# One-hot chunks of two tables in one instruction, a ring of eight, and group products on two column tiles

## The chip, the cores and the metric

The kernel runs on one core of a Trainium2 chip. The metric is the device time of one execution in microseconds, here the median of several runs. The engines named below are TensorE (PE, with its weight loads as PEld), VectorE (DVE), ScalarE (ACT), GpSimd (POOL) and SyncE (SP), which only issues transfers.

## What is computed

A recommendation tower over 2048 samples. For each sample, one row of 128 numbers is taken from each of 26 tables (`e`), the dot products of all pairs of these rows and of each row with the sample's dense features are formed, and three dense layers follow.

```
e     = stack([tbl_t[ids[:, t]] for t in range(26)], axis=1)       # 2048 x 26 x 128
sd    = einsum('bfd,bd->bf', e, dense)                             # each row with the dense features
ss    = einsum('bfd,bgd->bfg', e, e)                               # all pairs of rows
z     = concatenate([dense, sd, ss[:, iu, ju]], axis=1)            # upper triangle
h     = concatenate([z, dense], axis=1)
h     = relu(h @ W_top1 + b_top1);  h = relu(h @ W_top2 + b_top2)  # 512, 256
y     = h @ W_top3
```

One table has 125000 rows, eight have 12500, and the others 1250 or 1000.

## The kernel before

The batch is cut into 8 halves of 256 samples (`HALF`), each of two tiles of 128 (`t` = 0, 1). Rows come into the kernel in two ways. From 16 tables (18 in half 0) GpSimd gathers them, one indirect transfer of 128 rows for a table and a tile; TensorE turns these blocks so that the 128 numbers of a row lie across partitions (`turn`, lines 456 to 466), and ScalarE or VectorE copies them from PSUM into `embT` (`turn_copy`). From eight tables of 1000 rows (`HOT`) and two of 1250 (`BIG`, not in half 0), rows are looked up by TensorE: a table lies in SBUF as 8 or 10 chunks of 125 rows, each split into a high and a low part, and for each chunk VectorE makes a one-hot matrix (`one_hots`, line 867: is the id equal to this row's number?), 125 rows by 256 samples. A chunk then takes two products, high and low, that add up in PSUM (`hot` and `look_up`, lines 428 to 448). Two tables share a bank of PSUM, and ScalarE copies it into `embT` (`hot_out`).

A half has 84 chunks (64 in half 0). `onehot` is a ring of 22 chunks (`RING`); VectorE writes a slot again once the table that it belonged to is done (`hot_done`, counted in tables), and TensorE starts a table once its last chunk is there (`onehot_ready`, also in tables). 22 chunks of the next half are made ahead, in gaps of the half before (`one_hots_ahead`); the other 62 follow in `one_hots_rest` at the start of `half(k)`.

The group products (`gram`, lines 468 to 487) take four samples at a time: their weights, 32 columns of `embT` each, go to four column tiles of the array, and each tile multiplies 26 columns of its own sample. A sample has 27 slots in `embT`, the first for the dense features. A bank of PSUM holds 8 groups of four, a tile has four such banks. VectorE copies the lower 64 partitions of a bank to `dots`, ScalarE the upper 64 (`dots_out`). These products are fp32, and each appears as two instructions in the trace.

The order of each engine's work is written out by hand. In `half(k)`, TensorE does the look-ups, the transposes of tile 0 with layer 2 of two halves back, the products of tile 0, layer 3, the transposes of tile 1 with layer 1 of the half before, and the products of tile 1. SP's queue spills `dots` to HBM and fetches the pairs back in another order for layer 1 (`spill_dots`, `fetch_pairs`), and loads ids and dense features for later halves; each wait on SP holds back all that is queued behind it. At the start it also loads the tables and weights, each of which waits for one of three staging buffers (`load_job`), while ScalarE and VectorE split them into high and low parts (`split`). GpSimd gathers tile by tile and waits before each for an index copy that VectorE makes (`stage_next`) when the transposes of that tile in the half before are done.

Of the kernel before, what the change touches and what calls it, by code (L numbers as in the profile page):

```python
# [26 lines left out]
JT = TILE // SPG  # L27
# [30 lines left out]
CHUNKS = [HOT_CH] * NH + [BIG_CH] * NB  # L58
LOOKED = (8, 10, 10, 10, 10, 10, 10, 10)
RING = 22  # L60
EARLY = 3
# [25 lines left out]
def chunks_before(k, i=0):  # L87
    return sum(sum(CHUNKS[:n]) for n in LOOKED[:k]) + sum(CHUNKS[:i])


def table_of(chunk):

    k = max(i for i in range(NHALF) if chunks_before(i) <= chunk)
    return tables_before(k) + max(i for i in range(LOOKED[k]) if chunks_before(k, i) <= chunk)
# [60 lines left out]
def build(nc, ids_tiles, ids_hot, dense_t, tables, w1_dense, w1_pairs, b1, w2, b2, w3, spill, y):  # L155
# [4 lines left out]
    with ctx:  # L160
# [12 lines left out]
        embT = sb("embT", [D, 2, JT * SPG * SLOTS + 6])  # L173
        onehot = sb("onehot", [128, RING, HALF], f32r)
# [68 lines left out]

        DOTS_PS = [hot_ps + dots_ps] * (2 * NHALF - 1) + [dots_ps + turn_ps]
# [3 lines left out]
        def rows(slot, first, count):  # L248
            v = embT[:, slot, 0:JT * SPG * SLOTS].rearrange("d (j s r) -> d j s r", j=JT, s=SPG)
            return v[:, :, :, first:first + count]  # L250

        def dots_part(t, b, side):

            at = t * JT + GPB * b
            return dots[64 * side:64 * side + 64, :, at:at + GPB]

        def dots_bank(tile, b, side):
            v = DOTS_PS[tile][b % 4][64 * side:64 * side + 64, 0:GPB * 32].rearrange("p (g c) -> p c g", g=GPB)
            return v[:, 0:COLS, :]
# [13 lines left out]
        NEEDS = [*range(NH), BIG_A, BIG_B1]  # L273
# [15 lines left out]
        def _(sp):  # L289
            def load_cast(part, half, first=0):  # L290

                a, b = (first * HALF, EARLY * HALF) if part == 0 else (EARLY * HALF, (NH + NB) * HALF)
                src = ids_hot[bass.ds(half, 1), a:b]
                sp.dma_start(ids_cast[:, a:b], bass.AP(src.tensor, src.offset, [[0, 128], [1, b - a]]))\
                  .then_inc(s_cast[part], 16)
# [14 lines left out]
            def load_job(j):  # L310
# [17 lines left out]
            sp.dma_start(ids_cast[:, 0:HALF], bass.AP(ids_hot.tensor, ids_hot.offset, [[0, 128], [1, HALF]]))\  # L328
              .then_inc(s_cast_first, 16)
# [8 lines left out]
            load_job(5)  # L338
            load_job(6)
            sp.dma_start(ids_sb[:, 0:2 * NHALF, :], ids_tiles).then_inc(s_ids, 16)  # L340
# [35 lines left out]
            def load_next(k):  # L376
# [50 lines left out]
        def _(pe):  # L427
            def hot(k, i):

                j = i // 2  # L430
                if i % 2 == 0 and j >= 2:
                    pe.wait_ge(hot_in, 1 + copies_before(k) + j - 1)
                if k and i in (0, 2):
                    pe.wait_ge(dots_v, 2 * GB * k - 3 + j)
                    pe.wait_ge(dots_a, 2 * GB * k - 3 + j)
                if k == 0 or (k == 1 and i >= NH):
                    pe.wait_ge(split_lo, NEEDS[i] + 1)
                pe.wait_ge(onehot_ready, tables_before(k) + i + 1)
                out = hot_ps[j % 2][:, (i % 2) * HALF:(i % 2 + 1) * HALF]
                high, low = (hot_hi[:, i, :], hot_lo[:, i, :]) if i < NH else (big_hi[:, i - NH, :], big_lo[:, i - NH, :])  # L440
                look_up(out, high, low, chunks_before(k, i), CHUNKS[i]).then_inc(hot_done, 1)

            def look_up(out, high, low, at, count):
                for c in range(count):
                    for side, part in enumerate((high, low)):
                        mm = nc.tensor.matmul(out, part[:, c * D:(c + 1) * D], onehot[0:HOT_K, (at + c) % RING, :],  # L446
                                              start=(c == 0 and side == 0), stop=(c == count - 1 and side == 1))
                return mm
# [19 lines left out]
            def gram(k, t):  # L468
# [6 lines left out]
                pe.wait_ge(hot_in, 1 + copies_before(k + 1))  # L475
                for b in range(GB):
# [118 lines left out]
            def first_half():  # L595
                parts = (0, 2), (2, 4), (4, GR)
                for n in range(LOOKED[0]):
                    hot(0, n)
                    if 0 <= n - 4 < len(parts):
                        turn(0, 0, *parts[n - 4], opening=True)  # L600
# [489 lines left out]
```

## Time and profile before

| | |
|---|---|
| median of 3 runs | 430.66 us (428.28 to 434.24) |
| the profiled execution | 431.27 us, of which 429.5 us are the span of the core |
| mean granted clock of TensorE | 0.956 |
| TensorE busy (weight loads) | 350.8 us, 82% (328.6 us, 77%) |
| VectorE busy | 276.4 us, 64% |
| GpSimd busy | 256.9 us, 60% |
| ScalarE busy | 144.6 us, 34% |

Busy time is the time in which at least one instruction of an engine runs; instructions of one engine overlap, so the mean duration of one is longer than its distance to the next. Where a row gives several instructions, the distance is the row's time less the duration of the last one, divided by one less than their number.

### The profile page before, as it was taken

What the parts mean: (1) busy time and instruction counts of PE and PEld (TensorE: products, weight loads), DVE (VectorE), ACT (ScalarE), POOL (GpSimd) and SP (SyncE); (2) the same over time, 40 slices, a digit from 0 to 9 for tenths busy, and PEclk for the clock granted to TensorE, in tenths of its full rate; (3) what the DMA queues carried; (4) which work ended last, traced back from release to release, by engine and by line L of the source; (5) the groups of instructions that cost most, each with busy time, mean ns of one, the idle gap of its engine ahead of it and who ended that gap; (6) DMA issues with size and microseconds to landing.
All of it is one profiled execution on the core that took longest, in us unless ns stands there. A gap on an engine that the chain in (4) does not pass through costs nothing.

```text
span 429.5 us, 14700 instructions
## 1 busy us (share of the span) xinstructions
PE 350.8 (82%) x6325; PEld 328.6 (77%) x6325; DVE 276.4 (64%) x859; ACT 144.6 (34%) x319; POOL 256.9 (60%) x268
## 2 busy tenths in 40 slices
PE   0667477878898798898898798988997898987977
PEld 0566277768788798788787698887997798887877
DVE  4997578963399436976299523985399544962223
ACT  2245332152322433234420624125511533124442
POOL 6777777777772577707776477715777477730000
PEclk9999888997899989999999988999999998999989
DMA  7977557342274024421274122631273323640000
GB/s 206 264 195 229 150 184 169 88 137 55 54 184 133 27 57 120 131 102 48 52 184 129 48 57 63 169 128 36 52 170 87 109 52 77 170 125 5 13 5 1
DMA packets 39245, 45.75 MB, mean 107 GB/s; under 512 B 26348, under 2 KB 30725, under 8 KB 39181
## 3 DMA queue, kind: packets, MB, share of 16 engines
q1 hardware_dynamic: 30861, 27.76, 23.1%
q0 software_dynamic: 8320, 17.06, 15.0%
q8 instruction: 50, 0.82, 0.8%
q14 instruction: 14, 0.11, 0.1%
HBM read 39.94 MB, written 4.85 MB: 104 GB/s over the span
## 4 chain that ended last, share of the span: by engine, by line
PE 45%; DVE 32%; issue 9%; POOL 8%; DMA 3%; ACT 2%; DVEq 0%; POOLq 0%
DVE onehot L877 31%; PE misc_ps L528 14%; PE hot_ps L446 9%; POOL emb L415 8%; PE turn_ps L464 6%; PE dots_ps L484 6%; PE hot_ps L484 5%; PE misc_ps L583 2%; DMA ids_cast<-ids_hot 2%; ACT embT L712 2%; DMA emb<-tbl,index 1%; PE hot_ps L528 1%; PE turn_ps L528 1%; PE turn_ps L506 0%; DMA index<-ids_tiles 0%
## 5 line engine op out<-in xcount | busy, mean ns | idle before, releaser
L415 POOL DMA_INDIRECT emb<-tbl,index x260 | 256.1, 985 | 122.6 <-issue 76.9
L877 DVE TENSOR_SCALAR onehot<-ids_cast,row_id 125x256 fp32r<-125x256 int32 x652 | 201.8, 380 | 22.5 <-PE hot_ps L446 15.5
L446 PE MATMUL hot_ps<-onehot,hot_hi 125*128 125x256 f32 x512 | 134.4, 299 | 26.8 <-DVE hot_lo L850 17.1
L446 PE MATMUL hot_ps<-onehot,hot_lo 125*128 125x256 f32 x512 | 129.8, 291 | 1.2 <-issue 1.2
L446 PEld LDWEIGHTS hot_ps<-onehot,hot_hi 125*128 125x128 f32 x512 | 102.4, 200 | 34.6 <-issue 21.1
L446 PEld LDWEIGHTS hot_ps<-onehot,hot_lo 125*128 125x128 f32 x512 | 102.5, 200 | 0.3 <-issue 0.3
L712 ACT ACTIVATE embT<-hot_ps 128x256 f32<-128x256 f32 x78 | 31.8, 485 | 143.7 <-PE hot_ps L446 135.3
L712 ACT ACTIVATE embT<-turn_ps 128x512 f32<-128x512 f32 (+1 forms) x64 | 36.8, 609 | 37.7 <-PE turn_ps L464 37.7
L464 PE MATMUL turn_ps<-ident,emb 128*128 128x128 f32 x260 | 40.3, 290 | 8.9 <-ACT embT L712 5.2
L484 PE MATMUL dots_ps<-embT 128*32 128x26 f32 x2048 | 31.5, 200 | 19.2 <-issue 18.4
L484 PEld LDWEIGHTS dots_ps<-embT 128*32 128x32 f32 x2048 | 26.4, 115 | 23.3 <-issue 21.0
L446 PE MATMUL hot_ps<-onehot,big_hi 125*128 125x256 f32 x140 | 35.3, 291 | 9.4 <-DVE onehot L877 6.3
L464 PEld LDWEIGHTS turn_ps<-ident,emb 128*128 128x128 f32 x260 | 31.5, 150 | 11.7 <-issue 7.0
L846 DVE COPY dots<-hot_ps 64x208 f32<-64x208 f32 x30 | 11.0, 366 | 41.7 <-PE hot_ps L484 41.7
L446 PEld LDWEIGHTS hot_ps<-onehot,big_hi 125*128 125x128 f32 x140 | 26.7, 190 | 11.9 <-ACT embT L712 8.6
L446 PE MATMUL hot_ps<-onehot,big_lo 125*128 125x256 f32 x140 | 34.1, 282 | 0.0
L484 PE MATMUL hot_ps<-embT 128*32 128x26 f32 x1920 | 26.6, 197 | 4.6 <-ACT embT L712 2.1
L484 PEld LDWEIGHTS hot_ps<-embT 128*32 128x32 f32 x1920 | 22.6, 112 | 9.4 <-issue 3.1
L446 PEld LDWEIGHTS hot_ps<-onehot,big_lo 125*128 125x128 f32 x140 | 26.7, 191 | 0.0
L528 PE MATMUL misc_ps<-pairs_hi,w1p_lo 128*128 128x256 f32 (+1 forms) x87 | 25.1, 289 | 0.8 <-issue 0.8
L846 DVE COPY dots<-dots_ps 64x208 f32<-64x208 f32 x32 | 11.7, 365 | 21.4 <-PE dots_ps L484 21.4
L528 PE MATMUL misc_ps<-pairs_hi,w1p_hi 128*128 128x256 f32 (+1 forms) x87 | 25.3, 292 | 0.0
(123 smaller groups left out, 399.5 us busy)
## 6 DMA issues: line engine op xcount, KB each, us to landing
ids_cast<-ids_hot SPq DMA_DIRECT2D x9, 896.0 KB
spill<-dots SPq DMA_DIRECT2D x28, 169.0 KB
emb<-tbl,index POOLq DMA_INDIRECT x260, 3.4
ids_cast<-ids_hot SPq DMA_DIRECT2D x8, 384.0 KB, 4.2
dots<-tbl SPq DMA_DIRECT2D x3, 448.0 KB
pairs_all<-tbl SPq DMA_DIRECT2D x3, 448.0 KB
dense<-dense_t SPq DMA_DIRECT2D x9, 128.0 KB, 5.2
h<-tbl SPq DMA_DIRECT2D x2, 448.0 KB
```

Of the source, the lines that this page charges most:

```text
L415: pool.indirect_dma_start(emb[:, t, n * D:(n + 1) * D], None, tables[table], bass.IndirectOffsetOnAxis(index[:, t, table:table + 1], 0)).t ...
L446: mm = nc.tensor.matmul(out, part[:, c * D:(c + 1) * D], onehot[0:HOT_K, (at + c) % RING, :], start=(c == 0 and side == 0), stop=(c == cou ...
L464: mm = nc.tensor.transpose(turn_ps[u % 2][:, m * 128:(m + 1) * 128], emb[:, t, n * D:(n + 1) * D], ident[:, :])
L484: mm = nc.tensor.matmul(DOTS_PS[2 * k + t][b % 4][32 * s:32 * s + 32, m * 32:m * 32 + COLS], embT[:, t, one + 1:one + 1 + ROWS], embT[:, t ...
L528: mm = nc.tensor.matmul(out, w, x, start=start and n == 0, stop=stop and n == len(terms) - 1)
L583: mm = nc.tensor.matmul(ps[:, a:a + 1], h2[:, c, a * 128:(a + 1) * 128], w3s[:, c:c + 1], start=(c == 0), stop=(c == M2 - 1))
L712: return nc.scalar.activation(out, in_, ACT.Copy)
L846: return nc.vector.tensor_copy(out, in_)
L877: out = nc.vector.tensor_scalar(onehot[0:HOT_K, chunk % RING, :], ids_cast[0:HOT_K, i * HALF:(i + 1) * HALF], row_id[0:HOT_K, row:row + 1] ...
```

## The change

One-hots are made for two tables at once: an instruction compares 2 x 256 ids with one row number, and a slot of the ring, now `[128, 8, 2, 256]`, holds the pair. There are 42 pair chunks in a half (32 in half 0). `onehot_ready` and `hot_done` count pair chunks: TensorE waits before every chunk, does four products (two tables, high and low), and gives the slot back. The two tables of a pair write into two banks, and two pairs alternate over four banks (`hot_ps` and `dots_ps`). Eight pair chunks are made ahead, the other 34 at the start of a half.

In `embT` a sample now has 32 slots. Two neighbouring samples form one product: weights of 64 columns on one of two column tiles, 52 moving columns. Of the result only the two diagonal blocks are used, so each engine copies two blocks of 32 partitions where it copied one of 64.

On SP's queue, the ids of half 1 are loaded once the one-hots of half 0 are made, ahead of the loads of the layers' weights; the loads of ids for later halves wait for the first eight chunks of a half only. At the start, tables are split in pairs between runs of one-hots.

```
-RING = 22
-EARLY = 3
+RING = 8
+EARLY = 2
...
-        embT = sb("embT", [D, 2, JT * SPG * SLOTS + 6])
-        onehot = sb("onehot", [128, RING, HALF], f32r)
+        embT = sb("embT", [D, 2, JT * SPG * ROWS + 2])
+        onehot = sb("onehot", [128, RING, 2, HALF], f32r)
...
+        HOT_PS = hot_ps + dots_ps
...
         @block.sync
+            load_ids(0, 0, 2).then_inc(s_cast[0], 16)
             load_job(0)
-            load_cast(0, 0, 1)
             load_job(1)
-            load_cast(1, 0)
+            load_ids(0, 2, 4).then_inc(s_cast_first, 16)
             load_job(2)
+            load_job(3)
+            load_ids(0, 4, NH).then_inc(s_cast[1], 16)
+            load_job(4)
             load_dense(0)
-            load_job(3)
-            load_job(4)
             load_job(5)
...
+            sp.wait_ge(onehot_ready, chunks_before(0, 1))
+            load_cast(0, 1)
             load_job(BIG_A)
             load_job(BIG_B0)
-            sp.wait_ge(onehot_ready, EARLY)
-            load_cast(0, 1)
...
+            sp.wait_ge(onehot_ready, chunks_before(1))
+            load_cast(1, 1)
             for j in range(W1P, NJ):
                 load_job(j)
...
-                sp.wait_ge(onehot_ready, tables_before(k + 1))
-                load_cast(1, k + 1)
+                if k:
+                    sp.wait_ge(onehot_ready, chunks_before(k + 1))
+                    load_cast(1, k + 1)
                 if k < NHALF - 1:
-                    sp.wait_ge(onehot_ready, tables_before(k + 1) + EARLY)
+                    sp.wait_ge(onehot_ready, chunks_before(k + 1, 1))
                     load_cast(0, k + 2)
...
         @block.tensor
+            def hot(k, j):
+                if j >= 2:
+                    pe.wait_ge(hot_in, 2 + copies_before(k) + j - 1)
+                elif k:
+                    pe.wait_ge(dots_v, 2 * GB * k - 2 + 2 * j)
+                    pe.wait_ge(dots_a, 2 * GB * k - 2 + 2 * j)
...
+                banks = HOT_PS[2 * (j % 2):2 * (j % 2) + 2]
+                small = 2 * j < NH
+                at, count = chunks_before(k, j), pair_chunks(j)
                 for c in range(count):
+                    pe.wait_ge(onehot_ready, at + c + 1)
+                    for u, ps in enumerate(banks):
+                        for side in range(2):
+                            table = ((hot_hi, hot_lo) if small else (big_hi, big_lo))[side][:, 2 * j + u - (0 if small else NH), :]
+                            mm = nc.tensor.matmul(ps[:, 0:HALF], table[:, c * D:(c + 1) * D],
+                                                  onehot[0:HOT_K, (at + c) % RING, u, :],
+                                                  start=(c == 0 and side == 0), stop=(c == count - 1 and side == 1))
+                    mm.then_inc(hot_done, 1)
...
                     for m in range(GPB):
-                        for s in range(SPG):
-                            one = ((GPB * b + m) * SPG + s) * SLOTS
-                            mm = nc.tensor.matmul(DOTS_PS[2 * k + t][b % 4][32 * s:32 * s + 32, m * 32:m * 32 + COLS],
-                                                  embT[:, t, one + 1:one + 1 + ROWS], embT[:, t, one:one + COLS],
-                                                  start=True, stop=True, tile_position=(0, 32 * s))
+                        for side in range(2):
+                            one = ((GPB * b + m) * SPG + 2 * side) * ROWS
+                            two = embT[:, t, one:one + 2 * ROWS].rearrange("d (s r) -> d s r", s=2)
+                            out = DOTS_PS[2 * k + t][b % 4][64 * side:64 * side + 64, m * 64:(m + 1) * 64]
+                            mm = nc.tensor.matmul(out.rearrange("p (s c) -> p s c", s=2)[:, :, 0:COLS],
+                                                  embT[:, t, one + 1:one + 1 + 2 * ROWS], two[:, :, 0:COLS],
+                                                  start=True, stop=True, tile_position=(0, 64 * side))
...
         @block.scalar
-                    copy(dots_part(t, b, 1), dots_bank(2 * k + t, b, 1)).then_inc(dots_a, 1)
+                    for s in (2, 3):
+                        out = copy(dots_part(t, b, s), dots_bank(2 * k + t, b, s))
+                    out.then_inc(dots_a, 1)
...
         @block.vector
-                    old = chunk - RING
-                    if old == 0 or (old > 0 and table_of(old) != table_of(old - 1)):
-                        dve.wait_ge(hot_done, table_of(old) + 1)
-                    row = c if i < NH else HOT_CH + c
-                    out = nc.vector.tensor_scalar(onehot[0:HOT_K, chunk % RING, :], ids_cast[0:HOT_K, i * HALF:(i + 1) * HALF],
-                                                  row_id[0:HOT_K, row:row + 1], None, ALU.is_equal)
-                    if c == CHUNKS[i] - 1:
-                        out.then_inc(onehot_ready, 1)
+                    if chunk >= RING:
+                        dve.wait_ge(hot_done, chunk - RING + 1)
+                    row = c if 2 * j < NH else HOT_CH + c
+                    ids = ids_cast[0:HOT_K, 2 * j * HALF:(2 * j + 2) * HALF].rearrange("p (u n) -> p u n", u=2)
+                    nc.vector.tensor_scalar(onehot[0:HOT_K, chunk % RING, :, :], ids, row_id[0:HOT_K, row:row + 1],
+                                            None, ALU.is_equal).then_inc(onehot_ready, 1)
...
             def first_half():
                 dense_rows(0)
-                for n in range(EARLY, NH):
-                    one_hots(chunks_before(0, n), chunks_before(0, n + 1))
-                    split(n)
+                for j in range(2, NH // 2):
+                    split(2 * j)
+                    split(2 * j + 1)
+                    one_hots(chunks_before(0, j), chunks_before(0, j + 1))
...
                 dense_rows(k)
                 if not last:
                     dve.wait_ge(s_cast[0], 16 * (k + 2))
-                    one_hots_ahead(k + 1, 0, 8)
+                    one_hots_ahead(k + 1, 0, 6)
                     stage_next(k, 0)
-                    one_hots_ahead(k + 1, 8, 4)
                 dots_out(k, 0, {2: lambda: pair_lo(q, 0), 3: lambda: pair_lo(q, 1)},
-                         {} if last else {b: (12 + b, 1) for b in range(GB)})
+                         {})
...
-                            one_hots_ahead(k + 1, *((16, 3) if g == 1 else (19, RING - 19)))
+                            one_hots_ahead(k + 1, *((6, 1) if g == 1 else (7, 1)))
```

## Rows read from the trace of the kernel before

**Rows 1.** The page: the chain that ended last, shares of the span by line.
```profile
DVE onehot L877 31%; PE misc_ps L528 14%; PE hot_ps L446 9%; POOL emb L415 8%; PE turn_ps L464 6%; PE dots_ps L484 6%; PE hot_ps L484 5%; PE misc_ps L583 2%; DMA ids_cast<-ids_hot 2%; ACT embT L712 2%; DMA emb<-tbl,index 1%; PE hot_ps L528 1%; PE turn_ps L528 1%; PE turn_ps L506 0%; DMA index<-ids_tiles 0%
```

**Rows 2.** Windows: look-up stage 2, the sum of all six, half 2's rest. Start:end us, busy us.
```profile
113.34:138.14 24.80, 22.72 (x176) 21.59 (x171) 21.98 (x74) 4.77 (x11) 15.05 (x16) 0.96 0.49 133
...
sum 150.35, PE 134.87 PEld 128.05 DVE 132.65 ACT 28.58 POOL 99.27; mean PE 22.48 PEld 21.34 DVE 22.11 ACT 4.76 POOL 16.54
...
138.14:162.62 24.48, 22.08 (x624) 20.53 (x622) 10.36 (x34) 11.52 (x26) 14.88 (x15) 0.93 0.19 54
```

**Rows 3.** Chain of waits, look-up stage 3 (start, us, what); one product of TensorE's timeline.
```profile
163.01 1.23 issue
164.24 1.96 PE hot_ps L446 x15
...
166.30 19.17 DVE onehot L877 x62
...
185.51 2.66 PE hot_ps L446 x20
...
164.47 0.28 PE L446 MATMUL hot_ps<-onehot,hot_lo 125*128 125x256 f32 x1
```

**Rows 4.** Timeline of VectorE (halves 1, 3) and GpSimd: start, us, instruction, idle before.
```profile
65.89 19.36 DVE L877 TENSOR_SCALAR onehot<-ids_cast,row_id 125x256 fp32r<-125x256 int32 x62 [3.01 <-DMA ids_cast<-ids_hot]
...
187.09 2.19 DVE L877 TENSOR_SCALAR onehot<-ids_cast,row_id 125x256 fp32r<-125x256 int32 x8
...
62.81 0.95 POOL L415 DMA_INDIRECT emb<-tbl,index  x1 [0.30 <-issue]
64.06 0.94 POOL L415 DMA_INDIRECT emb<-tbl,index  x1 [0.30 <-issue]
...
66.56 0.95 POOL L415 DMA_INDIRECT emb<-tbl,index  x1 [0.30 <-issue]
67.81 0.95 POOL L415 DMA_INDIRECT emb<-tbl,index  x1 [0.30 <-issue]
...
193.38 0.95 POOL L415 DMA_INDIRECT emb<-tbl,index  x1 [9.61 <-DVE index L846]
```

**Rows 5.** Who waited for whom: total us, times, longest.
```profile
POOL emb L415 <- DVE index L846: 43.9, 7, 10.9
```

**Rows 6.** Chain and VectorE's timeline, end of half 0 and half 1.
```profile
47.26 4.89 DMA emb<-tbl,index
...
58.28 7.59 DMA ids_cast<-ids_hot
...
88.05 1.32 ACT embT L712 x3
...
35.48 1.27 DVE L850 TENSOR_TENSOR hot_lo<-pairs_all,hot_hi 125x1024 fp32r<-125x1024 f32 x1
```

**Rows 7.** Windows: the group products of half 0's two tiles, and of all 16.
```profile
40.44:45.40 4.96, 3.33 (x255) 2.84 (x256) 4.74 (x13) 2.92 (x6) 3.99 (x4) 1.00 0.66 204
54.58:59.81 5.23, 4.00 (x255) 3.74 (x256) 3.98 (x12) 1.88 (x5) 4.01 (x5) 0.74 0.29 56
...
sum 77.10, PE 54.19 PEld 47.79 DVE 36.79 ACT 39.80 POOL 52.77; mean PE 3.39 PEld 2.99 DVE 2.30 ACT 2.49 POOL 3.30
```

**Rows 8.** Timeline of a tile's weight loads; line 484: ns (minimum, median, maximum), idle ahead.
```profile
193.19 0.53 PEld L484 LDWEIGHTS hot_ps<-embT 128*32 128x32 f32 x52
...
L484 PEld LDWEIGHTS hot_ps<-embT x1920: 105/109/158, 40.4 to 389.9; 128*32 128x32 f32 x192
...
  issue: 47.6, 50
```

**Rows 9.** Timeline of TensorE behind that tile: final layer, transposes.
```profile
197.78 1.05 PE L583 MATMUL misc_ps<-w3s,h 128*128 128x1 f32 x8
198.69 1.07 PE L464 MATMUL turn_ps<-ident,emb 128*128 128x128 f32 x8
```

**Rows 10.** Timeline of VectorE: one copy of products out of PSUM.
```profile
161.04 0.37 DVE L846 COPY dots<-hot_ps 64x208 f32<-64x208 f32 x1 [0.77 <-PE hot_ps L484]
```

More of the change, by code:

```diff
@@ L84, in copies_before, with pair_chunks, chunks_before @@
     return tables_before(k) // 2
[L87 to L94, printed above, removed]
+def pair_chunks(j):
+    return HOT_CH if 2 * j < NH else BIG_CH
+def chunks_before(k, j=0):
+    return sum(pair_chunks(i) for h in range(k) for i in range(LOOKED[h] // 2)) + sum(pair_chunks(i) for i in range(j))
 GR = (NG + 3) // 4
@@ L248, in rows, with dots_part, dots_bank @@
         def rows(slot, first, count):
-            v = embT[:, slot, 0:JT * SPG * SLOTS].rearrange("d (j s r) -> d j s r", j=JT, s=SPG)
+            v = embT[:, slot, 0:JT * SPG * ROWS].rearrange("d (j s r) -> d j s r", j=JT, s=SPG)
             return v[:, :, :, first:first + count]
-        def dots_part(t, b, side):
+        def dots_part(t, b, s):
             at = t * JT + GPB * b
[L255 to L259, printed above, removed]
+            return dots[32 * s:32 * s + 32, :, at:at + GPB]
+        def dots_bank(tile, b, s):
+            v = DOTS_PS[tile][b % 4][32 * s:32 * s + 32, :].rearrange("p (g c) -> p c g", g=GPB)
+            return v[:, s % 2 * 32:s % 2 * 32 + COLS, :]
         jobs = [(n % RAW, HOT_K, HOT_CH * D, hot_hi[:, n, :], hot_lo[:, n, :]) for n in range(NH)]
@@ L272, in build @@
         TABLE_JOBS = [*range(NH), BIG_A, BIG_B0, BIG_B1]
-        NEEDS = [*range(NH), BIG_A, BIG_B1]
+        NEEDS = [1, 3, 5, 7, BIG_B1]
         def landed(slot, through):
@@ L289, in _, with load_ids, load_cast @@
         def _(sp):
[L290 to L295, printed above, removed]
+            def load_ids(half, first, last):
+                src = ids_hot[bass.ds(half, 1), first * HALF:last * HALF]
+                return sp.dma_start(ids_cast[:, first * HALF:last * HALF],
+                                    bass.AP(src.tensor, src.offset, [[0, 128], [1, (last - first) * HALF]]))
+            def load_cast(part, half):
+                load_ids(half, *((0, EARLY) if part == 0 else (EARLY, NH + NB))).then_inc(s_cast[part], 16)
             def load_dense(half):
@@ L443, in look_up @@
-            def look_up(out, high, low, at, count):
-                for c in range(count):
[L445 to L448, printed above, removed]
+            def hot(k, j):
[4 more added lines that the diff above has]
+                    pe.wait_ge(dots_a, 2 * GB * k - 2 + 2 * j)
+                if k == 0 or (k == 1 and j == NH // 2):
+                    pe.wait_ge(split_lo, NEEDS[j] + 1)
+                banks = HOT_PS[2 * (j % 2):2 * (j % 2) + 2]
+                small = 2 * j < NH
+                at, count = chunks_before(k, j), pair_chunks(j)
+                for c in range(count):
+                    pe.wait_ge(onehot_ready, at + c + 1)
[6 more added lines that the diff above has]
+                    mm.then_inc(hot_done, 1)
@@ L596, in first_half @@
                 parts = (0, 2), (2, 4), (4, GR)
[L597 to L600, printed above, removed]
+                for j in range(LOOKED[0] // 2):
+                    hot(0, j)
+                    if j >= 2:
+                        turn(0, 0, *((0, 2) if j == 2 else (2, GR)), opening=True)
                 gram(0, 0)
@@ L606, in half @@
                 q, p, last = k - 1, k - 2, k == NHALF - 1
-                for n in range(LOOKED[k]):
-                    hot(k, n)
+                for j in range(LOOKED[k] // 2):
+                    hot(k, j)
                 if p < 0:
@@ L718, in hot_out @@
             def hot_out(k, j):
-                act.wait_ge(hot_done, tables_before(k) + 2 * j + 2)
-                row = 1 + (NG + 2 * j if 2 * j < NH else NG - NB)
-                for t in range(2):
-                    v = hot_ps[j % 2][:, :].rearrange("d (f t j s) -> d t j s f", f=2, t=2, j=JT)
-                    out = copy(rows(t, row, 2), v[:, t])
+                act.wait_ge(hot_done, chunks_before(k, j + 1))
+                for u in range(2):
+                    row = 1 + (NG + 2 * j if 2 * j < NH else NG - NB) + u
+                    v = embT[:, :, 0:JT * SPG * ROWS].rearrange("d t (x r) -> d t x r", r=ROWS)
+                    out = copy(v[:, :, :, row], HOT_PS[2 * (j % 2) + u][:, 0:HALF].rearrange("d (t x) -> d t x", t=2))
                 out.then_inc(hot_in, 1)
@@ L933, in first_half @@
                 dve.wait_ge(s_cast[0], 32)
-                one_hots_ahead(1, 0, 4)
+                one_hots_ahead(1, 0, 2)
                 split(BIG_B0)
                 dve.wait_ge(split_lo, BIG_A + 1)
-                dots_out(0, 0, {1: lambda: split(W1P)}, {b: (4 + b, 1) for b in range(GB)})
+                dots_out(0, 0, {1: lambda: split(W1P)}, {2: (2, 1), 3: (3, 1)})
                 split(BIG_B1)
@@ L994, in _ @@
             dve.wait_ge(s_rowid_f, 1)
-            for n in range(EARLY):
-                dve.wait_ge(s_cast_first if n == 0 else s_cast[0], 16)
-                one_hots(chunks_before(0, n), chunks_before(0, n + 1))
-                split(n)
+            dve.wait_ge(s_cast[0], 16)
+            one_hots(0, RING)
+            split(0)
+            split(1)
+            split(2)
+            split(3)
+            dve.wait_ge(s_cast_first, 16)
+            one_hots(RING, 2 * RING)
             dve.wait_ge(s_cast[1], 16)
```

37 lines of the change are left out of this document (12 added, 25 removed).

## The prediction

> **What bounds the kernel now.** The page comes first: TensorE is the busiest engine (82%), yet the costliest entry of the chain of waits is VectorE's one-hot line, with 31% of the span [rows 1]. An average over unlike stages decides nothing, so the windows by stage come next. From half 2 on, a half is a look-up stage (25.06 us on average, 150.35 us over the six) and about as much again of transposes, group products and layers, 24.48 us in half 2 [rows 2].
>
> The chain through half 3's look-up stage shows what the stage waits for. TensorE loses 1.23 us to "issue" near its start and multiplies the 16 chunks of the first table. Only then, at 166.30, does VectorE move: its 22 slots were full, and a slot comes free by whole tables. Then 62 one-hots in a row take 19.17 us, and TensorE still has the 20 products of the last table to do, 2.66 us [rows 3]. So: head 3.2 us on average (25.06 less 19.2 and 2.66), body VectorE, tail 2.66. TensorE by itself would be quicker: 15 products in 1.96 us, of which 0.28 is the last one's own, are 0.12 us each, and 168 of them 20.2 us [rows 3].
>
> VectorE's rate then needs a close look. In the stretch where GpSimd issues gathers all the time, 62 one-hots take 19.36 us, 0.31 each; where GpSimd sits idle (9.61 us up to 193.38), 8 take 2.19 us, 0.27 each, and rather 0.26, as the last one's latency is in it. So a gather, one every four one-hots, costs VectorE some 0.2 us. GpSimd keeps its 1.25 us beat with one-hots beside it (66.56 to 67.81) and without (62.81 to 64.06) [rows 4].
>
> **The change, part by part.**
>
> *Pairing.* How much of a one-hot's 0.26 us is a fixed cost no row shows. If none is, an instruction for two tables costs twice today's [rows 4]: 0.52 us without gathers, 0.62 with them. Bounds: 0.58 if 0.04 us is fixed, 0.73 if a gather hits every instruction. I take 0.62: 256 elements in 0.26 us look like one after the other, and gathers run through nearly all of a look-up stage. So the pairing itself saves nothing.
>
> *Ring of eight, taken up chunk by chunk.* The ring holds 16 table chunks instead of 22, so 34 pair instructions (68 chunks) remain in the stage instead of 62 chunks: 34 x 0.62 = 21.1 us, less 0.4 because gathers pause near its end: 20.7. The head shrinks from 16 products to four: about 0.22 + 2 x 0.12 + 0.28 plus 0.1 to hand over, 0.85 us. A head of 16 at 0.12 would take 2.1 us and took 3.2; half of that excess (fetching, half clock) I keep, 0.55. The tail shrinks from 20 products to four, 0.75. Sum 22.85 against 25.06, in six stages **-13.2 us** (bounds: 21.5 us a stage at 0.58 an instruction, 23.4 if all of the head's excess stays: -21 and -10). What is late next is VectorE again: its 0.62 for a chunk is more than TensorE's 0.48, so the wait added before every four products stops TensorE often, but only until a one-hot that it needs anyway. Behind that wait stand only products of the same chunk, and ScalarE's copy of the pair.
>
> *Ahead of the ring.* Six pair instructions run after the dense rows (3.1 to 3.7 us) while TensorE does transposes and layer 2, so the index copy behind them moves by up to a microsecond. GpSimd waits for indices 43.9 us in seven halves, 6.3 each [rows 5]; that hides it.
>
> *First half.* Until 52.2 the gathers set the order (36 of them, then 4.89 us to land). Afterwards today's kernel waits 7.59 us for the ids of half 1, whose transfer starts at 58.28 behind all weight loads; VectorE is idle from 62.88 and begins at 65.89, and the stage ends at 88.05 [rows 4, 6]. The change puts that transfer, and a wait for the last one-hot of half 0, ahead of the weight loads. Today that work ends at 36.8 with the split of 35.48 [rows 6]; splits in pairs make VectorE wait for a table more, and I expect 39 to 42. The ids are then there long before 62. The weight loads queued behind this wait on SP start 2 to 5 us later; the gathers cover that up to 52.2, and beyond it what is late is the fold of the dense weights, up to 1.5 us. VectorE starts at about 62.3, needs 21.1, TensorE 0.75: 84.1 against 88.05, **-4 us** (bounds -5.5 and -1.5).
>
> *Group products.* 16 tiles take 77.10 us, 4.82 each, the 14 of halves 1 to 7 66.9 us [rows 7]. A pass over four groups (four weight loads of 32 columns, four products of 26 columns) takes 33 ns: 52 loads in 0.53 us, of which 0.11 is the last one's own [rows 8]. A tile has 64 such passes, 2.1 us; most of the rest is waiting for instructions, 47.6 us counted on both of TensorE's rows, half of that in time [rows 8]. What sets the 33 ns? The final layer answers: one moving column, 128 weight columns, and still the transposes behind its 8 products start 0.91 us after them, 114 ns each [rows 9]. So a pass costs what its weight load costs, and between 32 and 128 columns a line gives 0.84 ns a column: 60 ns for 64. Moving 52 fp32 columns hides behind that, as transposes move 128 in at most 0.13 us (8 in 1.07 [rows 9]). After the change a tile has 64 passes of two: 3.85 us. Bounds: 33 ns if width cost nothing, 114 if the two halves of the array loaded one after the other. I take 60, since four narrow loads evidently ran together. Half as many instructions, used four times more slowly, should leave little of the fetch stall; I keep 0.45 us: 4.3 a tile, 14 x 4.3 = 60.2, **-6.7 us**.
>
> The Trainium skill says the opposite of the weight-load reading (TensorEngine Tiling (Array Packing), Instruction Overhead): a product with a free dimension of 1 has the latency of one with 60, each having some 60 cycles of overhead. By that rule 52 columns would cost what 26 do, and a pass would stay at 33 ns; here one column costs 114 [rows 9], which speaks against it.
>
> *Copies of the products.* Each engine makes two copies of 32 partitions for one of 64, 64 more on each. A copy takes 0.37 us on VectorE [rows 10]; one of half the partitions lies between 0.19 and 0.37, and I take 0.33, near the row, as the elements in a line stay the same. TensorE needs 0.95 us for a quarter tile, two copies 0.65, so they hide, except after the last tile: **+0.3 us**. Had TensorE gone faster than 0.65, they would become the bound.
>
> *Free.* ScalarE's look-up copies stay two per pair; the wider embT rows change only strides; the dense and spill transfers move up, since SP no longer waits for a one-hot of the next half.
>
> **Sum.** 431.27 (profiled execution, 0.1% from the median 430.66) - 13.2 - 4 - 6.7 + 0.3 = 407.7: **408 us**.
>
> **Rivals.**
> 1. *Wide weight loads do not run together* (slower). A pass costs 114 ns, a tile 64 x 0.114 + 0.45 = 7.75 us, 14 of them +41.6 instead of -6.7: 456 us. It decides above 87 ns a pass, where the 17 us gained elsewhere are used up. For it: half as many tiles work at once. Against it: 33 ns for four loads of 32.
> 2. *Width costs nothing*, a pass being paid by its instructions. A tile takes 64 x 0.033 + 0.45 = 2.56 us, 14 of them -31.1: 383 us. Against it: 114 ns for one moving column [rows 9].
> 3. *Each long one-hot is hit by a gather*: 0.73 us, 34 of them 24.8, a stage 27 us, +11 over six, and nothing gained in half 1: 436 us. Against it: a gather comes every 1.25 us, two instructions apart [rows 4].
> 4. *The gathers become the bound.* If a gather had to wait for the one-hot under way, now twice as long, up to 0.26 us would be added to 1.25: 32 x 1.51 = 48.3 us a half, against 46.1 forecast (half 2's 24.80 + 24.48 [rows 2], less 2.2 and less two tiles at 0.5): six times 2.2, 421 us. Against it: the beat of rows 4 is the same with and without one-hots. The Trainium skill has such a lock (SBUF — State Buffer, section on the two separate sides): whichever of the two engines starts first holds the shared port for its whole instruction. In these rows only VectorE pays.
> 5. *The finer hand-over gains nothing*, as TensorE restarts at every chunk: no stage gain, 421 us.
>
> **Chances.** Forecast 0.68; rival 1 0.09; rival 2 0.06; rival 3 0.05; rival 4 0.05; rival 5 0.07. 2% is about what a measurement can tell from no change: below 422 is faster, above 439 slower. Rivals 4 and 5 lie at that edge and count half to each side: faster 0.68 + 0.06 + 0.06 = 0.80; same 0.05 + 0.06 = 0.11; slower 0.09. The range goes down by the bounds of the look-up stage (8), of half 1 (1.5) and by a fetch stall that is gone (14 x 0.45, 6) to 393, and up by theirs (3, 2.5) and a stall of twice 0.45 (6) to 420, and on to 424 for rivals 4 and 5; rivals 1 to 3, 0.20 in all, stay outside.
>
> **What would show it.** In the trace of after: one-hots of 512 columns 0.6 us apart; first one-hot of a look-up stage about 1 us after its first product, last product within 1 us of the last one-hot; stage about 22.9 us; half 1's ending near 84; weight loads of 64 columns, a pass near 60 ns; a tile near 4.3 us and fetch waits under 10 us; GpSimd's wait for indices above 3 us a half. The forecast is wrong if a pass costs over 87 ns, or if a one-hot costs 0.73.

## The result, and the profile after

The changed kernel takes 391.64 us (median of 4 runs, 390.29 to 392.73) against 431.27 of before: a ratio of 0.908, 95% interval 0.901 to 0.915. The forecast was 408 us. The profiled execution took 390.62 us with a span of 388.8. Some executions fall into a slower state with a lower granted clock; ratios compare fast ones alone, so that they need not be the quotient of the medians beside them.

The page: the chain of waits by engine, then the gathers and the one-hots (count, busy us, mean ns, idle before).

```profile
POOL 62%; issue 19%; PE 15%; ACT 2%; DMA 1%; DVE 0%; POOLq 0%
...
L418 POOL DMA_INDIRECT emb<-tbl,index x260 | 276.7, 1064 | 80.7 <-issue 79.0
L884 DVE TENSOR_SCALAR onehot<-ids_cast,row_id 125x512 fp32r<-125x512 int32 x326 | 148.2, 511 | 3.9 <-DMA ids_cast<-ids_hot 3.5
```

VectorE, 31% of the chain before [rows 1], is gone from it; GpSimd has 62%. The windows (start:end, length, busy time of PE, PEld, DVE, ACT, POOL, granted clock) say where the time went: half 1's look-up stage, that of half 2, the sum of the six, half 2's rest and the first of its two tiles of group products.

```profile
68.20:88.46 20.26, 20.26 (x172) 20.26 (x169) 20.05 (x48) 6.64 (x12) 15.99 (x15) 1.00 0.58 143
...
111.82:132.07 20.25, 20.25 (x172) 20.25 (x169) 20.12 (x47) 7.11 (x15) 15.68 (x15) 1.00 0.52 133
...
sum 121.50, PE 121.50 PEld 121.50 DVE 119.55 ACT 42.67 POOL 94.08; mean PE 20.25 PEld 20.25 DVE 19.93 ACT 7.11 POOL 15.68
...
132.07:154.56 22.49, 21.53 (x371) 20.59 (x369) 9.90 (x26) 13.76 (x31) 17.31 (x18) 1.00 0.30 88
...
137.31:141.03 3.72, 3.72 (x128) 3.72 (x128) 2.25 (x6) 3.25 (x9) 2.83 (x3) 1.00 0.21 56
```

A stage now takes 20.25 us, which is 168 products at 0.12: TensorE never stops in it. The windows before reach to the end of a stage's last product, and those here 0.16 us less far; counted alike, the six give 27.9 us, twice the forecast. A tile takes 3.72 us from its first product to its last, in each of halves 1 to 7, against 4.82 on average [rows 7]. But half 1's last look-up product ends at 88.62, where it ended at 88.01, and behind the stages TensorE waits for gathers, 18.4 us in all, where it had waited 4.4. The waits (total us, times, longest), and the idle time of TensorE on the line of the group products:

```profile
PEld turn_ps L467 <- DMA emb<-tbl,index: 18.4, 15, 4.5
...
  issue: 5.1, 5
```

From half 3 on a half lasts 42.72 us, stage to stage. That is 32 gathers at 1.335 us, and a gather used to come every 1.25 [rows 4]. GpSimd's timeline (start, us, instruction, idle before) has them: two of half 1, and, first, the last of half 0, which used to start at 50.3.

```profile
58.37 0.94 POOL L418 DMA_INDIRECT emb<-tbl,index  x1 [0.30 <-issue]
...
73.28 1.28 POOL L418 DMA_INDIRECT emb<-tbl,index  x1 [0.30 <-issue]
74.87 1.28 POOL L418 DMA_INDIRECT emb<-tbl,index  x1 [0.30 <-issue]
```

So three things want an explanation: the quick one-hots, the slow gathers, and the waits for instructions, 47.6 us on the line of the group products before [rows 8] and 5.1 now.

### The profile page after: what moved, and what is told of

The parts are those of the page before. It is cut to its first block, busy times and chain, and to the rows that moved or that the text cites. A ratio compares the mean times of both kernels' runs of the same rounds, so it can differ in the third digit from the quotient of the medians.

```text
span 388.8 us, 10410 instructions
## 1 busy us (share of the span) xinstructions
PE 343.2 (88%) x4277; PEld 332.8 (86%) x4277; DVE 254.7 (65%) x598; ACT 180.8 (47%) x383; POOL 277.5 (71%) x268
## 4 chain that ended last, share of the span: by engine, by line
POOL 62%; issue 19%; PE 15%; ACT 2%; DMA 1%; DVE 0%; POOLq 0%
POOL emb L418 62%; PE misc_ps L533 4%; PE hot_ps L448 3%; PE dots_ps L448 2%; PE dots_ps L489 1%; PE hot_ps L489 1%; PE hot_ps L533 1%; PE turn_ps L533 1%; PE misc_ps L588 1%; PE turn_ps L467 1%; ACT dots L717 1%; DMA emb<-tbl,index 1%; DMA index<-ids_tiles 0%; ACT embT L717 0%; PE dots_ps L533 0%
## 5 line engine op out<-in xcount | busy, mean ns | idle before, releaser
L418 POOL DMA_INDIRECT emb<-tbl,index x260 | 276.7, 1064 | 80.7 <-issue 79.0
L884 DVE TENSOR_SCALAR onehot<-ids_cast,row_id 125x512 fp32r<-125x512 int32 x326 | 148.2, 511 | 3.9 <-DMA ids_cast<-ids_hot 3.5
L448 PE MATMUL hot_ps<-onehot,hot_hi 125*128 125x256 f32 x256 | 66.1, 296 | 16.8 <-DVE hot_lo L857 12.7
L448 PEld LDWEIGHTS hot_ps<-onehot,hot_hi 125*128 125x128 f32 x256 | 51.5, 201 | 17.3 <-issue 12.6
L448 PE MATMUL hot_ps<-onehot,hot_lo 125*128 125x256 f32 x256 | 64.9, 291 | 0.0
L448 PE MATMUL dots_ps<-onehot,hot_hi 125*128 125x256 f32 x256 | 62.3, 284 | 1.6 <-DVE onehot L884 1.6
L448 PE MATMUL dots_ps<-onehot,hot_lo 125*128 125x256 f32 x256 | 62.1, 283 | 0.0
L467 PE MATMUL turn_ps<-ident,emb 128*128 128x128 f32 x260 | 39.9, 284 | 18.7 <-DMA emb<-tbl,index 14.8
L448 PEld LDWEIGHTS hot_ps<-onehot,hot_lo 125*128 125x128 f32 x256 | 51.5, 201 | 0.0
L448 PEld LDWEIGHTS dots_ps<-onehot,hot_hi 125*128 125x128 f32 x256 | 49.1, 192 | 1.8 <-DVE hot_lo L857 1.8
L467 PEld LDWEIGHTS turn_ps<-ident,emb 128*128 128x128 f32 x260 | 29.5, 145 | 24.4 <-DMA emb<-tbl,index 18.4
L448 PEld LDWEIGHTS dots_ps<-onehot,hot_lo 125*128 125x128 f32 x256 | 49.1, 192 | 0.0
L489 PE MATMUL hot_ps<-embT 128*64 128x52 f32 x960 | 34.2, 234 | 3.9 <-ACT embT L717 3.2
```

What stands on the lines that cost most here:

```text
L418: pool.indirect_dma_start(emb[:, t, n * D:(n + 1) * D], None, tables[table], bass.IndirectOffsetOnAxis(index[:, t, table:table + 1], 0)).t ...
L448: mm = nc.tensor.matmul(ps[:, 0:HALF], table[:, c * D:(c + 1) * D], onehot[0:HOT_K, (at + c) % RING, u, :], start=(c == 0 and side == 0), ...
L467: mm = nc.tensor.transpose(turn_ps[u % 2][:, m * 128:(m + 1) * 128], emb[:, t, n * D:(n + 1) * D], ident[:, :])
L489: mm = nc.tensor.matmul(out.rearrange("p (s c) -> p s c", s=2)[:, :, 0:COLS], embT[:, t, one + 1:one + 1 + 2 * ROWS], two[:, :, 0:COLS], s ...
L884: nc.vector.tensor_scalar(onehot[0:HOT_K, chunk % RING, :, :], ids, row_id[0:HOT_K, row:row + 1], None, ALU.is_equal).then_inc(onehot_read ...
```

## The experiments

Theory W: an instruction of 512 columns costs less than two of 256, and gathers beside it get slower. Its rivals stand in the expectations. The edits are shortened, in part in words.

**e1: narrow one-hots, all else as changed.**
```diff
-nc.vector.tensor_scalar(onehot[.., chunk % RING, :, :], ids, ...).then_inc(onehot_ready, 1)
+for u in range(2):
+    out = nc.vector.tensor_scalar(onehot[.., chunk % RING, u, :], ids[:, u, :], ...)
+out.then_inc(onehot_ready, 1)
```


> The changed kernel with every chunk's one-hots made by two 256-wide instructions again; ring, hand-over chunk by chunk and two column tiles stay. Theory W (the wide instruction pays two elements per cycle, and slows the gathers beside it): look-up stage back from 20.25 to 22.5-23.2 us, mean gather back from 1.064 to about 0.985 us, half 0's last gather lands some 7 us earlier, the period of a half 44 to 44.6 (TensorE's 41.8 + 2.6), total about 396 us (391 to 400). Rival H (the finer hand-over alone made the stage short, width is nothing): the stage stays at 20.2 us, total 380 to 385.

Measured: 401.15 us, ratio 0.926 (0.917 to 0.936). Chain and gathers on its page, one stage by windows, two gathers of that stage in GpSimd's timeline:
```profile
PE 84%; DMA 5%; ACT 5%; DVE 3%; issue 2%; SPq 1%; DVEq 0%
...
L418 POOL DMA_INDIRECT emb<-tbl,index x260 | 251.4, 967 | 106.0 <-issue 75.3
```
```profile
156.27:179.53 23.26, 23.26 (x172) 21.27 (x169) 23.14 (x74) 7.05 (x15) 17.59 (x19) 1.00 0.43 104
```
```profile
162.87 0.94 POOL L418 DMA_INDIRECT emb<-tbl,index  x1 [0.30 <-issue]
164.12 0.94 POOL L418 DMA_INDIRECT emb<-tbl,index  x1 [0.30 <-issue]
```
The stage takes 23.26 us, VectorE sets it (busy for 23.14 of them), and the gathers are quick. Rival H falls. The total lies just above the 391 to 400 of theory W. The width is worth about 8 us here (0.926 to 0.908 of 431): 3 us a stage, of which a half keeps 2 (periods of 44.76 and 42.72), less what half 0 loses.

**e2: four column tiles again; e3: four tiles and narrow one-hots.** In e2 the products and copies are those of the kernel before; e3 has e1's edit as well.
```diff
-for side in range(2): ... tile_position=(0, 64 * side)
+for s in range(SPG):  ... tile_position=(0, 32 * s)
```


> The changed kernel with the group products on four column tiles of 32, as before; one-hots stay wide. Theory W with GpSimd as the bound of a half: the tile goes from 3.72 back to 4.8 us from first to last start and the instruction-fetch stalls return, but of the 2.2 us per half about 0.9 lie under the gathers: period 42.7 to 44.0, total 400 us (398 to 403). Rival T (TensorE was the bound, the gathers are not): the whole 2.2 us shows, total 407. Rival F (fetch stalls came with something else than the number of instructions): tile 4.3, total 395.

> Both undone: two 256-wide one-hots per chunk and four column tiles; what is left of the change is the ring of eight, the hand-over by chunk, the order of half 0 and the copies. Theory W: stage 22.5-23.2, tile 4.8, no gather slowed: 396 + 14 x 1.1 = 411 us (406 to 416). The hand-over is then worth about 20 us of the 39.6, the width and the tiles the rest. Rival H: stage 20.2, total about 395. Rival N (the hand-over is worth nothing): total 425 to 431.

Measured: e2 415.05 us, ratio 0.951 (0.937 to 0.966); e3 421.47, ratio 0.966 (0.953 to 0.978). Two tiles by windows in e2, and TensorE's idle time on their line:
```profile
230.36:234.07 3.71, 3.25 (x257) 2.84 (x256) 1.89 (x5) 2.90 (x7) 3.02 (x3) 1.00 0.26 60
247.25:253.02 5.77, 3.62 (x256) 3.17 (x256) 1.36 (x4) 2.27 (x6) 4.55 (x5) 0.97 0.26 60
```
```profile
  issue: 52.8, 54
```
The quickest tile on four column tiles is as quick as one on two, 3.71 against 3.72; what makes it 5.77 is waiting for instructions. And it doesn't end with the tile. Windows of e2: another tile, and the 4.83 us behind it.
```profile
184.58:190.11 5.53, 3.64 (x258) 3.10 (x257) 2.03 (x5) 2.90 (x7) 4.31 (x5) 1.00 0.25 65
190.11:194.94 4.83, 4.83 (x37) 4.83 (x29) 1.82 (x4) 1.06 (x2) 3.61 (x5) 0.65 0.22 54
```
TensorE is idle for 1.9 of the tile's 5.53 us, and behind it works without a pause at a mean granted clock of 0.65; 0.50 would be the lower of its two levels (1.2 GHz). In the changed kernel every window above stands at 1.00. Theory W had this in neither sum, and both kernels came out slower than its 398 to 403 and 406 to 416. From the mean granted clocks (0.938 over e2's 412.3 us, 0.968 over the changed kernel's 388.8) the clock costs e2 at most 13 us more, an estimate that would cover what is missing; no run shows it apart. Two column tiles are worth 0.039 of the time (e3 to e1) and 0.043 (e2 to changed): 17 to 19 us. All of the change but the width and the column tiles (e3: the ring, the hand-over, the order at the start) leaves 0.966, some 10 to 20 us. The kernel before with two column tiles alone (e9) has no time: its `embT`, with wider rows, lacks 32 bytes of SBUF a partition.

**e7: is it the number of instructions or their rate?** Each group product is issued twice in a row.
```diff
-for side in range(2):
+for side in (0, 0, 1, 1):
```


> The changed kernel with every group product issued twice in a row to the same place, so that TensorE has as many instructions as before, 6325, but each group product still takes 29 ns. Tells why the fetch stalls went. Theory R (TensorE outruns the fetch only where its instructions are 15 ns apart): tile 7.45 us from first to last start, no gap above 0.3 us in it, total about 391 + 16 x 3.7 - 6 = 445 us. Rival N (it is the number of instructions): as many gaps of 1 to 2 us as before, tile 8.5, total about 460.

Measured: 439.31 us. One tile by windows, idle time on the line, instruction transfers on the page:
```profile
146.16:153.65 7.49, 7.49 (x256) 7.49 (x256) 3.31 (x8) 3.91 (x10) 5.68 (x6) 1.00 0.23 56
```
```profile
  issue: 5.1, 5
```
```profile
q8 instruction: 50, 0.82, 0.8%
```
As many instructions are fetched as before (50 packets; 34 in the changed kernel) and the stalls don't come back, so it is not their number. The places of the stalls tie them to the fetch. In the kernel before, 15 gaps between weight loads inside the tiles exceed 0.6 us; counted over all of TensorE's products they lie whole multiples of 125.6 apart, and each ends 1.2 to 1.6 us after an instruction packet of 16 KB has come on queue q8. The 16 such gaps of e2 are alike. What is left is the rate: four products in 33 ns [rows 8], 8 ns apart, outrun the fetch, and products 29 ns apart don't. (The 15 ns of the expectation are an average with stalls in it, 3.71 us for 256.)

**e4: narrow one-hots in half 0 alone.**
```diff
+if chunk < chunks_before(1) + RING:   # the first 40
+    two of 256
+else:
     one of 512
```


> The changed kernel with two 256-wide one-hots in half 0 alone (the first 40 chunks), wide ones after. Theory W: the 36 gathers of half 0 go back from 58.4 to about 51 us, the stage of half 1 starts some 6 us earlier, and the period of 42.72 us set by the gathers stays: 384 to 387 us. Rival (half 0 waits for something else than its gathers, splits or ids): 390 to 393.

Measured: 388.29 us, ratio 0.898 (0.891 to 0.905), 3 to 4 of the 5 to 8 us expected, and within the uncertainty none. The last gather of half 0 does come 8 us earlier, and half 1's stage starts at 61.37 and not at 68.20. Then this, in GpSimd's and VectorE's timelines:
```profile
64.56 0.94 POOL L418 DMA_INDIRECT emb<-tbl,index  x1 [0.30 <-issue]
65.81 1.24 POOL L418 DMA_INDIRECT emb<-tbl,index  x1 [0.30 <-issue]
67.36 9.60 POOL L418 DMA_INDIRECT emb<-tbl,index  x1 [0.30 <-issue]
...
64.89 12.82 DVE L889 TENSOR_SCALAR onehot<-ids_cast,row_id 125x512 fp32r<-125x512 int32 x32
```
One gather stands still for 9.60 us while 32 wide one-hots follow each other without a pause. Half 1 loses there what half 0 had won.

**e5, e6: a mixture.** Narrow in the first 40 chunks, and after that in every odd chunk (e5), or in two of three (e6).
```diff
+if chunk < chunks_before(1) + RING or chunk % 2:   # e6: chunk % 3
+    two of 256
+else:
     one of 512
```


> The changed kernel with two 256-wide one-hots for the first 40 chunks and for every odd chunk after; the even ones stay 512 wide. Theory W with a lock-out (a gather beside wide one-hots that follow each other without a pause doesn't get on, as in the 9.60 us gather of the run with narrow ones in half 0 alone; beside narrow ones it takes 0.945): the look-up stages stay at 20.3 us, the gathers' beat falls to about 1.29 us, no gather above 3 us, the period of a half falls from 42.72 to TensorE's 41.8, half 1's gain of 6 us is kept: 377 to 382 us. Rival T (TensorE already sets the period of after, gathers are beside it): 385 to 388. Rival D (VectorE falls behind with half of the chunks narrow): stage above 21.5, total 388 to 395.

> The same with only every third chunk wide after the first 40. Theory W: VectorE needs about 0.56 us a chunk on average and has 0.595 (34 chunks in 20.25 us), so the stage stays within 20.3 to 20.8; period 41.8 to 42.3; total 377 to 384 us. Rival D: stage 21.5 to 22.5, total 387 to 395.

Measured: e5 378.76 us, ratio 0.872 (0.864 to 0.880); e6 377.96, ratio 0.871 (0.861 to 0.882). Either beats both kernels. e5's page and windows (a stage, the rest behind it):
```profile
PE 82%; ACT 7%; DVE 6%; issue 3%; DMA 2%; SPq 0%; DVEq 0%; ACTq 0%
...
L418 POOL DMA_INDIRECT emb<-tbl,index x260 | 259.7, 999 | 80.7 <-issue 78.0
```
```profile
144.78:165.04 20.26, 20.26 (x172) 20.26 (x169) 20.13 (x63) 7.13 (x15) 15.69 (x16) 1.00 0.51 127
165.04:186.50 21.46, 21.13 (x370) 20.57 (x368) 11.33 (x32) 13.70 (x31) 16.28 (x18) 1.00 0.33 98
```
The stage keeps its 20.26, the rest falls from 22.49 to 21.46, and TensorE sets the end. A wide one-hot is needed only now and then; in between, the gathers get through. That the gathers set the changed kernel's period is shown by this: nothing but the one-hots' widths differs, and TensorE's waits for gathers, 18.4 us above, are gone from e5.

**e10: the mixture from half 1's ninth chunk on, all wide till then.** (The expectation says half 2's first; it was this.)
```diff
+if chunk >= chunks_before(1) + RING and chunk % 2:
+    two of 256
```


> The changed kernel with odd chunks narrow from half 2's first on, half 0 as in the changed kernel (all wide). Divides the 13 us between the changed kernel and the mixed one. Theory W: the steady period falls from 42.72 to 41.7 as in the mixed kernel, half 0 stays late (the look-up stage of half 1 starts at 66 to 68 us and not at 61): 391.6 - 6 x 1.0 = 385 us (383 to 387). Rival (all of it came from half 0): 390 to 392. Rival (half 0 gave nothing): 377 to 380.

Measured: 385.52 us (median of 4; without a ratio). So roughly half of the gain comes from half 0 and half from the later ones. Its period is 41.9 to 42.0 us, and GpSimd still leads its chain:
```profile
POOL 60%; issue 20%; PE 16%; ACT 2%; DMA 1%; DVE 0%; POOLq 0%
```

**p1: one-hots and gathers by themselves**, behind the last result.
```diff
+for width in (128, 256, 512, 1024): probe(width, 8)
+probe(512, 40)      # GpSimd starts eight gathers at the fourth
+probe(256, 80)      # and here
```


> The changed kernel with work added behind its last result: eight one-hots each of 128, 256, 512 and 1024 columns on VectorE alone, then forty of 512 back to back beside eight more gathers, then eighty of 256 beside eight more gathers. Theory W: alone, spacing is 0.13 us plus 0.52 ns a column (0.20, 0.26, 0.40, 0.66 us); beside the 512-wide ones the first gather doesn't end before they do (over 8 us) or takes 1.3 us at least, and each hit costs a one-hot 0.2 us; beside the 256-wide ones gathers take 0.945 us as alone, and hits cost VectorE alone. Rival S (gathers and one-hots slow each other alike at any width): gathers beside the 256-wide ones take as long as beside the 512-wide ones. Rival L (no lock-out: the 9.60 us were a late DMA): gathers of 1.0 to 1.5 us beside both.

VectorE's timeline: eight one-hots of each width alone; then the two groups beside gathers.
```profile
390.90 1.66 DVE L1068 TENSOR_SCALAR onehot<-ids_cast,row_id 125x128 fp32r<-125x128 int32 x8
392.59 2.19 DVE L1068 TENSOR_SCALAR onehot<-ids_cast,row_id 125x256 fp32r<-125x256 int32 x8
394.82 3.26 DVE L1068 TENSOR_SCALAR onehot<-ids_cast,row_id 125x512 fp32r<-125x512 int32 x8
398.11 5.39 DVE L1068 TENSOR_SCALAR onehot<-ids_cast,row_id 125x1024 fp32r<-125x1024 int32 x8
...
403.53 15.92 DVE L1068 TENSOR_SCALAR onehot<-ids_cast,row_id 125x512 fp32r<-125x512 int32 x40
428.59 21.09 DVE L1068 TENSOR_SCALAR onehot<-ids_cast,row_id 125x256 fp32r<-125x256 int32 x80 [9.14 <-DMA emb<-tbl,index]
```
And the gathers beside the last two:
```profile
406.17 1.14 POOL L435 DMA_INDIRECT emb<-tbl,index  x1 [43.18 <-DVE onehot L1068]
407.61 11.97 POOL L435 DMA_INDIRECT emb<-tbl,index  x1 [0.31 <-issue]
419.88 0.94 POOL L435 DMA_INDIRECT emb<-tbl,index  x1 [0.30 <-issue]
...
430.66 19.84 POOL L435 DMA_INDIRECT emb<-tbl,index  x1 [3.60 <-DVE onehot L1068]
```
From 512 to 1024 columns eight instructions take 2.13 us more, 0.52 ns a column; from 256 to 512, 1.07 us, the same. Less that, a one-hot of 256 (0.263 us from start to start in the group of 80) has about 0.13 us that its width doesn't change. The prices are as theory W had them. The lock-out, a gather that stands still until the row of one-hots ends, is there too; but it also struck beside the 256-wide ones, 19.84 us, against theory W.

**e8 and p2: is it the waits and signals?** In p1 each one-hot carried both, and in e1 only every second. e8 is the changed kernel with them at every second chunk. p2 has groups like p1's, with neither, one or both of them.
```diff
-if chunk >= RING:
-    dve.wait_ge(hot_done, chunk - RING + 1)
+if chunk >= RING and chunk % 2 == 0:
+    dve.wait_ge(hot_done, chunk - RING + 2)
```


> The changed kernel, all one-hots 512 wide, but VectorE waits for room and signals only at every second chunk (two chunks handed over at a time). In the runs so far gathers came through undelayed (0.945 us) where every second one-hot carried neither a wait nor a signal, and stood still where each carried both, beside 512-wide ones and, in the probe, beside 256-wide ones too (19.84 us). Theory L (it is the one-hots that follow each other each with a wait and a signal that keep the gather out, not their width): gathers 0.945 to 1.0 us, one-hots hit by 0.2 us instead, half 0 earlier as in the mixed kernels, period 41.8, total 376 to 381. Theory W (a 512-wide one-hot in itself delays the gather): gathers stay at 1.1 to 1.3 us, period 42.7, total 386 to 393. Against both: handing over two chunks at a time makes TensorE wait, stage above 20.8.

> The changed kernel with eight groups added behind its last result, each of one-hots back to back (32 of 512 columns or 64 of 256) beside six more gathers: 512 wide with no wait and no signal, with a signal on each, a wait on each, both on each, both on every second; 256 wide with neither, with both on each, with both on every second. All waits are long satisfied. Theory L: gathers take 0.945 us in the groups with neither or every second, over 8 us where each has both; the groups with one of the two tell which it is. Theory W: at 512 columns over 1.2 us in all five groups, at 256 columns 0.945 in those without both on each. Rival P (it is the phase between the gather's request and the rhythm of the one-hots, semaphores beside it): long ones in groups without semaphores too.

Measured: e8 391.79 us, ratio 0.901 (0.889 to 0.912), the stage 20.25, the gathers as slow as in the changed kernel (1074 ns on average, and 1064). In p2 (GpSimd's timeline): beside 512 columns without wait or signal; with both on each; with both on every second; then beside 256 columns with both on each.
```profile
389.75 1.32 POOL L435 DMA_INDIRECT emb<-tbl,index  x1 [28.80 <-DVEq L1065]
391.37 10.38 POOL L435 DMA_INDIRECT emb<-tbl,index  x1 [0.31 <-issue]
...
448.61 10.78 POOL L435 DMA_INDIRECT emb<-tbl,index  x1 [0.30 <-issue]
...
469.74 1.28 POOL L435 DMA_INDIRECT emb<-tbl,index  x1 [0.30 <-issue]
...
475.07 4.56 POOL L435 DMA_INDIRECT emb<-tbl,index  x1 [2.47 <-issue]
...
502.84 0.94 POOL L435 DMA_INDIRECT emb<-tbl,index  x1 [0.30 <-issue]
```
Theory L falls: the 512-wide groups stall a gather for 4.56 to 10.78 us with and without semaphores, and in the three 256-wide groups 18 gathers took 0.94 to 1.02 us. In each of the five wide groups one gather stood still to the end, after one to four had come in at 0.98 to 1.32 us; narrow one-hots kept one out once in the two probes. And in the changed kernel's half 1, wide ones follow each other 0.396 us apart, without a pause and with both semaphores, while five gathers come in at 1.25 to 1.28 us, two of them shown above (VectorE's timeline):
```profile
71.20 8.00 DVE L884 TENSOR_SCALAR onehot<-ids_cast,row_id 125x512 fp32r<-125x512 int32 x20
```
So width makes a gather slower, but what locks one out, and what lets another in between two instructions, is open. Rival P, the phase between the two, fits these runs and stays untested.

## Why the prediction was right or wrong

*Pairing* is the step that failed: "256 elements in 0.26 us look like one after the other", so that an instruction for two tables costs 0.62 us and "the pairing itself saves nothing". A pair costs 0.396 alone and stood at 0.47 from start to start in a stage of the changed kernel; half of the 0.26 was the fixed cost that the prediction said no row shows. Its bounds, 0.58 to 0.73, came from letting 0.04 us at most be fixed, and nothing in the rows held it there. The Trainium skill (VectorE: DVE Perf Modes, Mode 2×_2P — use both read ports for one tensor) has the rule that speaks against the step: an operation with one tensor source, from SBUF to SBUF, yields two results a cycle. By its 0.96 GHz that is 0.52 ns an element, as p1 measured.

*Ring and hand-over.* With the prediction's own price this step holds: e1, whose two narrow one-hots take 0.62 us a chunk, has stages of 23.26 us where 22.85 were forecast. The finer hand-over is worth about what was said (e3: 10 to 20 us with the order at the start, against 13.2 + 4), and rival 5 is out; so is rival 3, as a gather costs a wide one-hot nothing or 0.2 us, and only now and then. With the true price VectorE outruns TensorE, the stage falls to TensorE's 20.25, and -13.2 became -27.9.

*Ahead of the ring.* "That hides it" failed: GpSimd's 6.3 us of waiting in a half were gone. TensorE now needs 41.7 us a half (e5) and 32 gathers at 1.25 would take 40, which leaves 1.7; at 1.335 they take 42.7 and set the period. That is rival 4's mechanism, gathers that wait for one-hots, at a third of its price: 0.085 us a gather and not 0.26. Its 421 us came from 48.3 us of gathers a half beside 46.1 of the rest; both turned out shorter.

*First half.* -4 was forecast, +0.6 came. The ids are early, as forecast; but the gathers until 52.2, taken as fixed, ended 8 us later beside wide one-hots. e5 has the term without that: its stage of half 1 starts at 61.00 and ends at 81.7, for 62.3 and 84.1 forecast.

*Group products.* The pass has the size forecast: 128 products in 3.72 us are 59 ns a pass, for 60 from weight loads; rivals 1 and 2 are out. That weight loads set it stays argued: 52 moving columns at the 0.85 ns of the transposes (128 in 109 ns) would take 44, but no run varies the two apart. As a pass had cost 33 ns, the passes themselves got slower by 1.6 us a tile. Mis-sized was the fetch stall: 0.45 us a tile was kept, and none is left; the 14 tiles gave 14.8 us (66.9 to 14 x 3.72) for 6.7. The lower clock behind the tiles was not in the sum at all; with all that follows from the tiles, e2 and e3 put the part at 17 to 19 us.

*Copies.* 32 partitions take what 64 took [rows 10], not 0.33 (VectorE's timeline); they hide all the same.
```profile
155.44 0.37 DVE L853 COPY dots<-dots_ps 32x208 f32<-32x208 f32 x1
```

Together, against 431.27: stages -27.9 (forecast -13.2), half 1 +0.6 (-4), tiles -14.8 (-6.7). That makes 389.2, and 390.62 was measured. The 1.4 us between them are the waits for gathers, less what the clock behind the tiles and all else gave; no run divides them. All three terms were mis-sized, and that the total missed by no more than 17 us is in part luck: the error of the first half went the other way.

## To carry to other kernels

A duration at one width gives no price for another: look for two widths of the same operation in the trace before deciding what is fixed. When the bound engine gets faster, work out anew what the slack of each hidden engine was worth, and whether the faster one disturbs it. And where an engine waits for "issue", count the nanoseconds between its instructions, and not the instructions alone.

## What the hardware showed

One-hots of 512 columns back to back on VectorE can keep a gather of GpSimd out for as long as they last: 9.60 us in e4, 11.97 in p1, up to 10.78 in p2, where it takes 0.94 alone; VectorE loses nothing meanwhile (0.396 us each). They don't always: beside the 20 of the changed kernel's half 1 five gathers took 1.28 us at most. Beside 256-wide ones it is mostly VectorE that pays, some 0.2 us a gather [rows 4]; in p2, 32 of them take 9.63 us with six gathers and 8.48 without. The Trainium skill (SBUF — State Buffer, SBUF: two separate sides) describes a port that the two share, held for a whole instruction, and a gather that cannot write its descriptors meanwhile. The runs agree on who is kept out beside wide ones, but here it lasted over 24 to 30 of them.

TensorE can outrun the transfers of its instructions: products 8 ns apart stall for 0.6 to 2.3 us at a time (the kernel before, e2), and with products 29 ns apart no gap inside a tile exceeds 0.11 us (e7, the changed kernel).
